# Two chunks' positional sums as scans, product sums and expert bounds moved between engines, in a two-block transformer kernel

### What does this kernel compute?

```python
# x: (16, 256, 128); every norm is a layernorm modulated by per-batch columns
h = norm(x);  x = x + ga * attention(h)        # 16 heads, relative-position term, softmax
h = norm(x)                                    # expert layer: 16 experts, the top 4 weighted
gu   = einsum('th,ehf->tef', h, gate_up_proj) + gate_up_bias
gate = minimum(gu[..., ::2], 7);  up = clip(gu[..., 1::2], -7, 7)
act  = (up + 1) * gate * sigmoid(1.702 * gate)
x = x + gb * einsum('te,teh->th', scores, einsum('tei,eih->teh', act, down_proj) + down_bias)
h = norm(x)                                    # memory layer, HD = 1024 features
v = h @ Wv;  k = exp(10j * (h @ Wk));  rotor = exp(1j * t * freqs)
pos   = real(cumsum(v * rotor)          * conj(rotor)) / sqrt(t + 1)
assoc = real(cumsum(v * conj(k_before)) * k)           / sqrt(t + 1)   # k one position earlier
x = x + ga * (g0 * pos + g1 * assoc) @ Wo
h = norm(x);  xr, xk = mixes of h and h one position earlier
x = x + gb * sigmoid(xr @ Wr.T) * (relu(xk @ Wk2.T) ** 2 @ Wv2.T)
```

### What was edited?

Chunks 1 and 3 of the positional sums no longer go through the triangle matmuls, except in the last part: VectorE multiplies the values by the rotor tables, scans, and multiplies again, as it does for the associative products, and the values by position (`time_values`) are not computed for these chunks. In every step VectorE also adds the two positional products (`memory_s12`), so two pairs of matmuls instead of three go through Wo; in the last part there is no product sum at all and four pairs go through. The up half of each expert pair is bounded by two ScalarE operations (`up` from PSUM, `clip_up` in place) instead of one VectorE operation per half; the multiplication on VectorE adds where it took a maximum. The order of work in the steps, the first and the last part is new on TensorE, ScalarE and VectorE, with one score maximum less ahead of each step and the first phase matmuls moved from the end of one step to the start of the next. In the head the loads have another order and semaphores of their own, and rotor sines, cosines and the tables made of them come earlier.

```diff
+SUMS = (0, 1, 2, 3)
+UP_ACT = range(0, 8)
+LAST = B - 1
+SCANS = (1, 3)
...
+def scans(b):
+
+    return () if isinstance(b, int) and b == LAST else SCANS
...
                 if c == 0:
                     need(pe, "norm3", b, 1)
-                for n, s in ((0, "pr1"), (1, "pr2"), (2, "sum34")):
-                    need(pe, s, b, c + 1)
+                if c in sums(b):
+                    terms = ((0, "sum12", SUMS.index(c) + 1), (2, "sum34", c + 1))
+                elif isinstance(b, int) and b == LAST:
+                    terms = tuple((n, "pr" + str(n + 1), c + 1) for n in range(4))
+                else:
+                    terms = ((0, "pr1", c + 1), (1, "pr2", c + 1), (2, "sum34", c + 1))
+                for n, s, k in terms:
+                    need(pe, s, b, k)
                     for j in range(2):
                         last = mm(pb[:, 0:L], lhsT=wo[:, n // 2, 2 * c + j, :], rhs=prod[:, c % 2, n, j * L:(j + 1) * L],
-                                  start=(c == 0 and n == 0 and j == 0), stop=(c == CC - 1 and n == 2 and j == 1),
+                                  start=(c == 0 and n == 0 and j == 0), stop=(c == CC - 1 and n == (3 if isinstance(b, int) and b == LAST else 2) and j == 1),
                                   skip_group_check=True)
                 last.then_inc(S["wo"], 1)
 
...
+            def up(b, n):
+                need(act, "gu_ps", b, n + 1)
+                need(act, "dn", b, n - NU + 1)
+                for j in range(2):
+                    af(upc[:, n % NU, j * L:(j + 1) * L], ring[:, n % 2, 512 + j * L:512 + (j + 1) * L], ACT.Relu, scale=-1.0,
+                       bias=gub_t[:, 1, 2 * n + j:2 * n + j + 1]).then_inc(S["uprl"], 1)
+
+            def clip_up(b, n):
+                need(act, "uprl", b, 2 * n + 2)
+                af(upc[:, n % NU, :], upc[:, n % NU, :], ACT.Relu, scale=-1.0, bias=up_top[:, 0:1]).then_inc(S["upc"], 1)
...
-                ts(bd[:, 0, :], bd[:, 0, :], -1.0, LIMIT, ALU.mult, ALU.add)
-                ts(bd[:, 1, :], bd[:, 1, :], 1.0, None, ALU.add).then_inc(*mark("dve", "bd"))
+                ts(bd[:, :, :], bd[:, :, :], -1.0, LIMIT, ALU.mult, ALU.add).then_inc(*mark("dve", "bd"))
...
-            def up(b, n):
-                need(dve, "gu_ps", b, n + 1)
-                need(dve, "dn", b, n - NU + 1)
-                for j in range(2):
-                    ts(upc[:, n % NU, j * L:(j + 1) * L], ring[:, n % 2, 512 + j * L:512 + (j + 1) * L],
-                       gub_t[:, 1, 2 * n + j:2 * n + j + 1], LIMIT + 1.0, ALU.add, ALU.min).then_inc(S["upc"], 1)
-
             def expert_last(b, n):
-                need(dve, "upc", b, 2 * n + 2)
+                need(dve, "upc", b, n + 1)
                 need(dve, "gsc", b, n + 1)
                 stt(out=upc[:, n % NU, :], in0=upc[:, n % NU, :], scalar=1.0 - LIMIT, in1=gsc[:, n % NG, :],
-                    op0=ALU.max, op1=ALU.mult).then_inc(S["act"], 1)
+                    op0=ALU.add, op1=ALU.mult).then_inc(S["act"], 1)
...
             def memory_p(b, c):
                 h = c % 2
                 need(dve, "wo", b, c - 1)
-                need(dve, "v3_ps", b, c + 1)
-                for n, t in ((0, cos_s), (1, sin_s)):
-                    tt(prod[:, h, n, :].rearrange("p (n f) -> p n f", n=NT), pb_v[:, :].rearrange("p (n f) -> p n f", n=NT),
-                       t[:, :, c * L:(c + 1) * L], ALU.mult).then_inc(S["in" + str(n + 1)], 1)
+                if c in scans(b):
+                    need(dve, "val", b, c + 1)
+                    for n, t in ((0, cos_r), (1, sin_r)):
+                        tt(prod[:, h, n, :], val[:, h, :], t[:, 2 * c:2 * c + 2, :].rearrange("p k t -> p (k t)"),
+                           ALU.mult).then_inc(S["in" + str(n + 1)], 1)
+                else:
+                    need(dve, "v3_ps", b, sums_done(b, c) + 1)
+                    for n, t in ((0, cos_s), (1, sin_s)):
+                        tt(prod[:, h, n, :].rearrange("p (n f) -> p n f", n=NT), pb_v[:, :].rearrange("p (n f) -> p n f", n=NT),
+                           t[:, :, c * L:(c + 1) * L], ALU.mult).then_inc(S["in" + str(n + 1)], 1)
 
             def memory_o(b, c, n):
                 h = c % 2
                 t, bank = ((cos_r, pb_k), (sin_r, pb_v))[n - 1]
-                need(dve, "cs" + str(n), b, c + 1)
-                tt(prod[:, h, n - 1, :], bank[:, :], t[:, 2 * c:2 * c + 2, :].rearrange("p k t -> p (k t)"),
+                if c in scans(b):
+                    need(dve, "cu" + str(n), b, scans_done(b, c) + 1)
+                    sums = prod[:, h, n - 1, :]
+                else:
+                    need(dve, "cs" + str(n), b, sums_done(b, c) + 1)
+                    sums = bank[:, :]
+                tt(prod[:, h, n - 1, :], sums, t[:, 2 * c:2 * c + 2, :].rearrange("p k t -> p (k t)"),
                    ALU.mult).then_inc(S["pr" + str(n)], 1)
...
+            def memory_s12(b, c):
+                h = c % 2
+                need(dve, "pr1", b, c + 1)
+                need(dve, "pr2", b, c + 1)
+                tt(prod[:, h, 0, :], prod[:, h, 0, :], prod[:, h, 1, :], ALU.add).then_inc(S["sum12"], 1)
...
+                sp.dma_start(sc_all[:, :, :], gup.rearrange("e h f -> h e f")).then_inc(SET["ld_gu"], 16)
                 spread_first()
-                sp.dma_start(sc_all[:, :, :], gup.rearrange("e h f -> h e f")).then_inc(SET["ld_gu"], 16)
-                sp.dma_start(wdown[:, :, :], down.rearrange("e i h -> i e h")).then_inc(SET["ld_gu"], 16)
+                sp.wait_ge(S["qk_rows"], 16 * 18)
+                for n, w in enumerate((W_r, W_k, W_v)):
+                    sp.dma_start(ffn_raw[:, n, :], w).then_inc(SET["ld_f"], 16)
                 sp.dma_start(wout[:, :], Wout).then_inc(SET["ld_w"], 16)
                 sp.dma_start(wrout[:, :], router_w).then_inc(SET["ld_w"], 16)
-                for n, w in enumerate((W_r, W_k, W_v)):
-                    sp.dma_start(ffn_raw[:, n, :], w).then_inc(SET["ld_w"], 16)
+                sp.dma_start(wdown[:, :, :], down.rearrange("e i h -> i e h")).then_inc(SET["ld_d"], 16)
...
             def step(a, b, nx):
                 on_a, on_b, on_x = a is not None, b is not None, nx is not None
+                if on_b:
+                    phases(b, 0)
+                    phase_values(b, 0)
+                if on_a:
+                    scores(a, 7)
+                if on_b:
+                    time_values(b, 0)
                 if on_a:
                     need(pe, "k_sb", a, 1)
                 if on_b:
-                    phase_values(b, 0)
+                    phases(b, 1)
                 if on_a:
                     turn_max(a)
                 if on_b:
-                    phases(b, 1)
-                    time_values(b, 0)
+                    sums_2(b, 0)
+                    phase_values(b, 1)
                 if on_a:
                     scores_t(a, 0)
                     scores_t(a, 1)
                 if on_b:
-                    time_values(b, 1)
-                    phase_values(b, 1)
+                    sums_1(b, 0)
```

More of the change, by code:

```diff
@@ L55, with sums_done, scans_done, sums @@
 )
-LOADS = ("ld_c", "ld_m0", "ld_m1", "ld_qkv", "ld_gu", "ld_w", "ld_rel", "ld_vec", "ld_bl", "ld_row")
+LOADS = ("ld_c", "ld_m0", "ld_m1", "ld_qkv", "ld_gu", "ld_w", "ld_rel", "ld_vec", "ld_bl", "ld_row", "ld_f", "ld_d")
 MARKS = dict(
-    pool=("zero", "zerob", "iota_c", "ident", "identb", "iota", "ones_q", "ones_k", "inv",
+    pool=("zero", "zerob", "iota_c", "ident", "identb", "iota", "ones_q", "inv",
           "ones_t", "upper", "sel0", "sel1", "sel2", "sel3", "wgu_g", "wgu_u"),
     pe=("c_tr", "m0_ps", "rel_ps", "col_ps", "m1_ps", "m2_ps", "inv_ps", "bd_ps") + tuple("rot%d" % n for n in range(8)),
-    act=("c_sig", "wdown", "sin_r", "ang_abs", "cos_r"),
-    dve=("rel_0", "dbias_0", "t_col", "c_mul", "c_t", "mod_01", "rel_rep", "vec_p", "g_rep", "wqk", "cols",
+    act=("c_sig", "sin_r", "ang_abs", "cos_r", "wdown"),
+    dve=("rel_0", "dbias_0", "t_col", "ones_k", "c_mul", "c_t", "mod_01", "rel_rep", "vec_p", "g_rep", "wqk", "cols",
          "relb", "keep_1", "keep", "mod_rest", "mod_one", "abs0", "max0", "sgn0", "g0", "abs1", "max1", "sgn1", "g1", "mods", "bd_0", "bd",
-         "t_f", "ang_0", "turns", "whole", "inv_s", "gub_t", "ffn_w", "ffn_v", "ang_1", "ang_2", "ang_3", "ang") + tuple("tab%d" % n for n in range(8)) + ("wo_s", "wk_s"))
+         "t_f", "ang_0", "turns", "whole", "ang_1", "ang_2", "ang_3", "ang", "inv_s", "gub_t", "ffn_w", "ffn_v") + tuple("tab%d" % n for n in range(8)) + ("wo_s", "wk_s"))
+def scans(b):
+    return () if isinstance(b, int) and b == LAST else SCANS
+def sums_done(b, c):
+    return sum(k not in scans(b) for k in range(c))
+def scans_done(b, c):
+    return sum(k in scans(b) for k in range(c))
+def sums(b):
+    return () if isinstance(b, int) and b == LAST else SUMS
 def build(nc, x, Wqkv, bqkv, Wout, bout, rel_emb, router_w, router_b, gup, gub, down, downb, c0, wmod0,
@@ L732, in time_values @@
```

(71 more changed lines are left out.)

450 lines of the change are left out of this document (210 added, 240 removed).

### What did one profiled run look like?

How to read it: one execution, slowest core, us unless ns; L and a number is a source line. 1 busy time by engine, 2 the same in 40 slices (tenths; PEclk the granted TensorE clock), 3 DMA queues, 4 the chain that set the end, 5 groups by cost and what they waited for, 6 DMA issues and landing times.

```text
span 1496.6 us, 23517 instructions
## 1 busy us (share of the span) xinstructions
PE 1324.9 (89%) x7658; PEld 1042.8 (70%) x7658; DVE 1152.6 (77%) x2261; ACT 823.7 (55%) x1319; POOL 295.8 (20%) x261
## 2 busy tenths in 40 slices
PE   2655998989989898999989898999989898999986
PEld 2344686777868686777868687786868677786864
DVE  6625787888878887787878788887888788787765
ACT  1352555647465665647565664647555564746540
POOL 5112021121213022131302122130302113120200
PEclk9969899999999999999999999999999999999998
DMA  5430020200202020110202020020202011020000
GB/s 81 122 36 1 2 33 9 26 16 6 25 8 32 8 32 8 17 20 3 32 8 32 8 27 13 9 23 8 32 8 32 8 19 19 1 32 5 1 4 4
DMA packets 54664, 29.95 MB, mean 20 GB/s; under 512 B 3741, under 2 KB 53610, under 8 KB 54634
## 3 DMA queue, kind: packets, MB, share of 16 engines
q1 hardware_dynamic: 52744, 28.87, 13.4%
q10 hardware_dynamic: 1890, 0.70, 0.4%
HBM read 8.20 MB, written 2.10 MB: 7 GB/s over the span
## 4 chain that ended last, share of the span: by engine, by line
PE 63%; DVE 16%; issue 9%; ACT 4%; DMA 4%; POOL 3%; SPq 0%; DVEq 0%; POOLq 0%; ACTq 0%
PE ring L684 12%; PE pb L776 8%; PE pa L698 6%; DVE smax L1658 5%; PE pa L618 5%; PE ring L605 4%; PE pb_v L747 4%; PE pb_k L747 3%; DMA q_rows<-m_sb 3%; POOL gsc L392 2%; PE pb_k L713 2%; PE ring L671 2%; PE ring L582 2%; PE pb_v L740 2%; PE pb_v L749 2%
## 5 line engine op out<-in xcount | busy, mean ns | idle before, releaser
L392 POOL TENSOR_TENSOR gsc<-gsc,sc_all 128x512 f32<-128x512 f32 x128 | 166.6, 1307 | 381.7 <-ACT gsc L1237 380.1
L684 PE MATMUL ring<-ht,wgu 128*128 128x256 f32 x1024 | 240.2, 383 | 0.2 <-ACT sc_all L1225 0.2
L1232 ACT ACTIVATE gsc<-ring,gub_t 128x256 f32<-128x256 f32 x256 | 106.9, 468 | 200.4 <-PE ring L684 200.4
L684 PEld LDWEIGHTS ring<-ht,wgu 128*128 128x128 f32 x1024 | 192.9, 192 | 27.2 <-ACT sc_all L1225 0.7
L776 PE MATMUL pb<-prod,wo 128*128 128x256 f32 x768 | 179.5, 384 | 3.1 <-DVE prod L1800 3.1
L1724 DVE TENSOR_SCALAR prob<-ring,gub_t 128x256 f32<-128x256 f32 x256 | 110.4, 477 | 73.9 <-PE ring L684 73.9
L776 PEld LDWEIGHTS pb<-prod,wo 128*128 128x128 f32 x768 | 145.8, 191 | 26.5 <-DVE prod L1800 6.8
L1658 DVE TENSOR_REDUCE smax<-ring 128x4 f32<-128x1024 f32 x128 | 151.8, 1219 | 9.4 <-PE ring L582 9.4
L1786 DVE TENSOR_TENSOR_SCAN prod<-keep,prod 128x512 f32<-128x512 f32 x128 | 156.0, 1219 | 0.6
L1182 ACT ACTIVATE prob<-ring 128x1024 f32<-128x1024 f32 x128 | 130.0, 1028 | 20.4 <-PE ring L605 17.7
L698 PE MATMUL pa<-prob,wdown 128*128 128x256 f32 x512 | 128.1, 383 | 14.0 <-DVE prob L1730 14.0
(11 more groups left out here) (264 smaller groups left out, 2474.4 us busy)
## 6 DMA issues: line engine op xcount, KB each, us to landing
q_rows<-qk_part SPq DMA_DIRECT2D x144, 64.0 KB
k_rows<-qk_part SPq DMA_DIRECT2D x135, 64.0 KB
x_in<-in_L_attn_x_dram SPq DMA_DIRECT2D x16, 128.0 KB, 2.2
sc_all<-_L_ffn_gate_up_proj_dram SPq DMA_DIRECT2D x1, 2048.0 KB, 19.5
out_dram<-xo SPq DMA_DIRECT2D x16, 128.0 KB, 1.8
prob<-in_L_wmod_dram SPq DMA_DIRECT2D x2, 384.0 KB, 3.9
k_rows<-qk_part ACTq DMA_DIRECT2D x9, 64.0 KB
wo<-in_L_attn_Wo_dram SPq DMA_DIRECT2D x1, 512.0 KB, 4.5
```

Source lines behind the costliest of these rows:

```text
L392: pool.tensor_tensor(gsc[:, n % NG, :], gsc[:, n % NG, :], sca, ALU.mult).then_inc(S["gsc"], 1)
L684: last = mm(ring[:, n % 2, g * 512 + j * L:g * 512 + (j + 1) * L], lhsT=wgu[:, 2 * n + j, g, :], rhs=ht[:, :], start=True, stop=True, skip ...
L1232: af(gsc[:, n % NG, j * L:(j + 1) * L], ring[:, n % 2, j * L:(j + 1) * L], ACT.Relu, scale=-1.0, bias=gub_t[:, 0, 2 * n + j:2 * n + j + 1] ...
```

### How long did it take before?

| what | before |
|---|---|
| time, median of 3 runs | 1498.24 us (1497.09 to 1498.87) |
| time of the profiled execution, and its span | 1498.34 us, 1496.6 us |
| mean granted TensorE clock | 0.979 of full speed |
| TensorE matmul busy, whole span | 1324.9 us, 89% |
| VectorE busy | 1152.6 us, 77% |
| ScalarE busy | 823.7 us, 55% |
| GpSimd busy | 295.8 us, 20% |
| 13 input loads from 245.6 us (batch 3) to 1268.9 us (batch 15) | 85.3 us from one to the next |
| triangle matmuls, four groups | 80.8, 79.6, 49.2 and 49.2 us busy |
| matmuls of the values by position, L740 | 67.5 us busy |
| sums of two products on VectorE, L1800 | 59.5 us busy, 930 ns each |

### What happened to the run time?

Faster: a run takes 3.1% less time than it did.

The changed kernel takes 1452.89 us (1447.76 to 1455.05, 4 runs) against 1498.55 us before: a ratio of 0.969, 95% interval 0.9662 to 0.9717. It is faster, by about 46 us, where 113 us was forecast. The profiled execution has a span of 1450.9 us, 45.7 us less than the 1496.6 us before. This is one undisturbed loop step of the changed kernel, that is, one in which the granted clock stays at 1.00. The row gives start and end, length, busy time of TensorE, weight loads, VectorE, ScalarE and GpSimd (with the number of instructions), granted clock, DMA share and GB/s.

What follows compares the result with a forecast made beforehand. VectorE replaces TensorE as bound: a 78 us step, 7.3 us less, gives 102 to 110 us over fourteen to fifteen steps; head and first part add 5 to 15 us, together about 115 us, so 1385 us, range 1348 to 1432 us.

Steps and rivals of the forecast that it cites:

- the direction: Whole kernel: faster with chance 0.94, the same 0.02, slower 0.04.
- the loads of two engines: Loop step: VectorE gains net 1.7 us, to 70.1 us; ScalarE gains 12.4 us, to 63.1 us.
- VectorE's four new sums: Loop step: four added sums on VectorE at 0.93 us each.
- TensorE's load: Loop step: TensorE loses 14.0 us of Wo, triangle and position-value matmuls, from 80.1 us, leaving 66.1 us.
- VectorE at 90% gives a step of 78 us: Loop: VectorE, at 70.1 us, becomes the bound and is 90% busy, so a step takes 7.3 us less.
- The fear of ScalarE in the experts: Expert stage: ScalarE needs 3.3 us a pair, above TensorE's matmuls; without overlap about 1520 us; slower has chance 0.04.
- The ends: New head and first part give back perhaps 5 to 15 us of waits on weights.

### Why was the prediction wrong?

**The main cause.** The kernel is faster by 46 us, about 3%, as a loop step fell only from 85.2 to 82.8 us where 78 us was predicted. Its length is not set by the summed load of any engine. It is one pass of batch a through attention, norm, router, experts and norm, in order, plus the few operations of the other batches that the lists put right in its way; the rest of the memory layer of batch b fills gaps. So taking work off TensorE paid where it stood in the way. Cut a step at the input load, the first and the last exponential, the first gate bound, the last expert operation and the next load, and it has five stages. The third, norm and router, fell from 32.6 to 27.2 us. 3.0 us of those 5.4 were given back: the first stage, ahead of the first exponential, grew from 6.1 to 10.5 us, while the other three shrank by 1.3 us in sum.

What shows it is a run in which VectorE did its memory-layer work, the phases excepted, on 8 of 512 columns, and TensorE left out part of that layer's matmuls. VectorE was busy 36.4 us a step instead of 69.0. The exponentials, the experts and the last stage took 9.3, 23.7 and 12.2 us, as in the changed kernel. The first stage took 9.2 us instead of 10.5: with two narrow products ahead of them, the phases that ScalarE waits for there came earlier (the wait is 1.0 us instead of 1.9). The stage of norm and router took 30.7 us with its clock at 0.85, against 27.2 us at full clock; up to the point where the clock fell, 20.4 us into it, both kernels ran alike.

Where the 5.4 us come from is read from the two traces; no run puts that work back. Rows of ScalarE's timeline, before and after: the copy of the attention output, and the copy of the router's scores.

```profile
353.87 0.38 ACT L1194 ACTIVATE o_t<-ring 128x256 f32<-128x256 f32 x1 [1.71 <-PE ring L634]
...
370.38 0.38 ACT L1216 ACTIVATE sctb<-ring 48x256 bf16<-48x256 bf16 x1 [1.50 <-PE ring L656]
```

```profile
330.11 0.36 ACT L1217 ACTIVATE o_t<-ring 128x256 f32<-128x256 f32 x1
...
345.92 0.36 ACT L1239 ACTIVATE sctb<-ring 48x256 bf16<-48x256 bf16 x1
```

The first comes 6.9 us into the stage before and 4.6 us after, and from the second to the first gate bound it takes 9.2 and 6.7 us: 2.3 and 2.5 us. In TensorE's list three groups of triangle matmuls, about 1.5 us each, stood in either stretch before (the first of them started 0.8 us ahead of the stage); none stands in the first stretch after, and one in the second.

**Right: the direction, and the loads of two engines.** VectorE was put at 70.1 us a step and is busy 69.0, ScalarE at 63.1 and is busy 61.5. VectorE's four new sums were put at 0.93 us each, the mean before, and took 0.68.

**Off: TensorE's load.** It was put at 66.1 us by taking 14.0 us of group times off 80.1; it is 71.7 us. The groups did fall by 13.5 us (Wo 11.1 to 7.7, the four triangle groups 16.3 to 8.2, values by position 4.2 to 2.2), but TensorE's own busy time only by 8.1 us, from 79.8. All TensorE groups of a step add up to 93.9 us before and 80.9 us after, against busy times of 79.8 and 71.7 us: the times of neighbouring groups overlap, and overlapped time does not go away with the group.

**The step that failed: "VectorE at 90% gives a step of 78 us".** The prediction divided the largest load of an engine by a share and took the share for granted. VectorE is busy 69.0 of 82.8 us, 83%, and its load does not set the step. Running its four new scans on 8 of 512 columns took 3.8 us from it, 1.8 us of them outside the experts, and left the step at 82.8 us, although VectorE is busy 93% of the time there. 1.15 us of ScalarE's work ahead of the first exponential (sine, cosine and value copy of one chunk on 8 columns), taken out alone, made the step 0.9 us shorter. The 94% of TensorE before the change were no sign of a common bound either: TensorE filled the stage of the exponentials wholly (9.90 us of 9.90), and with 1.8 us less work there that stage fell by 0.6 us only.

The Trainium skill, page "Perfetto Trace Analysis", section "Identifying Performance Opportunities", calls the engine with the highest occupancy the one to optimize first, and says that in a kernel with several regimes the most contended engine changes with them. The second half agrees with the stages here. The first does not: VectorE is the busiest engine in four of the five stages, and nearly halving its work (69.0 to 36.4 us) shortened one of them, by 1.2 us.

**The fear of ScalarE in the experts.** The prediction feared that ScalarE, with 3.3 us for a pair, would hold the experts; ScalarE is busy 23.3 us for eight, 2.9 us a pair, and 98% of the stage. Yet with the up bounds back on VectorE that stage took 23.6 us instead of 23.7. With 3.0 us less on ScalarE, its second up bound on 8 of 512 columns, it took 23.0 us, and with 2.7 us less on TensorE as well 22.8 us. What holds it at 22.8 us was not isolated; the handing over from matmul to bound to weighting to product within a pair is the candidate that is left. The move of the bounds was still worth it: without it a step is 84.1 us and the time 1468.8 us. The last stage is then 13.6 us instead of 12.2, with VectorE busy 12.7 us of it instead of 11.8.

**The clock.** The prediction has no term for TensorE's clock. In every third step of the changed kernel it goes down to 0.50, the lower of its two levels (1.2 GHz), for about 10 us. The stretches of one such step (us, then busy time of TensorE, weight loads, VectorE, ScalarE and GpSimd; clock; DMA):

```profile
510.00:512.00 2.00, 0.86 (x6) 0.33 (x6) 1.70 (x4) 1.94 (x5) 0.00 (x0) 1.00 0.63 55
...
514.00:522.00 8.00, 8.00 (x25) 5.61 (x25) 7.31 (x11) 3.10 (x4) 0.00 (x0) 0.50 0.62 53
522.00:524.00 2.00, 2.00 (x7) 1.63 (x6) 0.25 (x1) 1.62 (x5) 0.00 (x0) 0.62 0.62 54
```

Such a step takes 86.9 us instead of 82.8, three times in the twelve intervals: 12.3 us in all that the loop would otherwise have gained. Without them the time would be about 1440 us, an estimate, still above the range of 1348 to 1432 us. Ahead of the fall TensorE had been waiting in the router stage, where it is now busy 22.2 of 27.2 us and was busy 32.1 of 32.6; but the steps without a drop have such waits as well. The Trainium skill, page "TensorE: Matmul & The Clock Gate", section "Terms", takes the penalty as the slow time times one minus the ratio; for about 10 us at half clock that is an estimate of 5 us, and the trace shows 4.1.

**The ends: undersized, and for another reason.** The head and first part were to give 5 to 15 us "of waits on weights". They gave 18.2 us, counted up to the copy of the maxima of batch 1. The weights of the experts had no part in it: the first gate bound of batch 0 starts at 103.95 us before and 104.20 us after. Rows of ScalarE's timeline, before and after (the last gate bound of batch 0, then the copy of the maxima of batch 1):

```profile
138.73 0.84 ACT L1232 ACTIVATE gsc<-ring,gub_t 128x256 f32<-128x256 f32 x2 [2.83 <-PE ring L684]
...
162.79 0.36 ACT L1172 ACTIVATE m_sb<-ring 48x256 bf16<-48x256 bf16 x1
```

```profile
125.87 0.82 ACT L1255 ACTIVATE gsc<-ring,gub_t 128x256 f32<-128x256 f32 x2
...
144.57 0.36 ACT L1192 ACTIVATE m_sb<-ring 48x256 bf16<-48x256 bf16 x1
```

13.1 us lie between the first and the last gate bound of batch 0. Before, the transposes and copies of the rotor tables stood between those experts; after, they come ahead of the first expert, during the attention. The rest lies behind the experts, where the scaling of Wo (3.2 us on VectorE) stood before. That this is the cause is read from the two traces; the end parts were not run by themselves.

### What carries over to other kernels?

In a software pipeline whose lists run in program order, cut the step at landmarks of the batch that passes through it and ask of each stage what its next landmark waits for; a busy share near 100%, even within one stage, can be filler that follows the pace and doesn't set it. Work that is taken off is worth at most what it frees on that pass, so price a change stage by stage, and look for what the new order puts ahead of the next landmark. A cheap test is to shrink a suspected group to a few columns and see whether the landmarks move.

### What did the runs show of the hardware?

A step with less work can take longer through TensorE's clock. With the memory layer cut down on VectorE and TensorE, the clock dropped in every step looked at (mean 0.92 to 0.94), and the kernel took 1458.3 us, against 1452.9 us with all its work. With 1.15 us less on ScalarE ahead of the exponentials no interval from the fourth on was longer than the others. With extra matmuls in the gaps six of twelve intervals were long instead of three. What decides between these was not found.

A sum of two products on VectorE took 930 ns on average before and 677 to 680 ns in the changed kernel, for the same shape. The average hides two cases. In the steps looked at, three of the four sums took 0.68 to 0.69 us, and one took 1.73 to 1.75 us:

```profile
382.69 1.74 DVE L1800 TENSOR_TENSOR prod<-prod 128x512 f32<-128x512 f32 x1
```

In each of the five steps looked at it started 0.08 to 0.09 us behind GpSimd's first weighting of an expert pair (here at 382.61 us). In the changed kernel's step no sum starts while GpSimd works. That the overlap is the cause was not tested by a run.

A change of ScalarE's function table takes the load and little more: the value copy ends at 314.87 us, the load starts at 314.88 us and lasts 1.28 us, and the first exponential starts at 316.18 us. The Trainium skill, page "ScalarE activation tables: per-element evaluation and per-set limits", section "What a function is on this engine", gives 1283 ns for the load, and the trace agrees.
